# A five-stage model on one core: half of a transform moved between the kernel's quarters, and a gate moved into attention's last sequence

### Which function is being tuned?

```python
h = tok(x)                                   # rows of a table; softmax over 64 clusters @ coarse embedding
h = h + ssm(layernorm(h))                    # K = sum of 16 damped exponentials; y = ifft(fft(u) * fft(K))
h = h + lstm_experts(layernorm(h))           # 8 experts, best 2 by a router
h = h + attention(layernorm(h))              # 8 heads of 64, softmax(q k^T / 8) v, then w_out
h = h + gated_experts(layernorm(h))

def gated_experts(x):
    w = softmax(relu(x @ gw1 + gb1) @ gw2 + gb2)      # over 8 experts
    best = softmax(top2(w))                           # their weights
    return sum(best[e] * (gelu(x @ we1[e] + be1[e]) @ we2[e] + be2[e]) for e in top2)
```

### Which lines change?

In the convolution stage the long sequence of VectorE is cut into pieces that run in another order, with two buffers for logits and shares (the second one in memory that the products use later). The statistics, the square root and the normalization are done for each half of the tiles; ScalarE normalizes both halves (VectorE did the first). K's quarters are turned and transformed as each becomes ready, and unit 0 of the transform stands on TensorE before group 2 of the tiles.

```diff
@@ embed_and_convolve, scalar @@
+            exp_group(0)
+            exp_group(1)
+            for g in range(2):
+                take_turned(g)
+                take_coarse(g)
+                if g == 0:
+                    take_kernel(0)
+            deviation(0)
+            take_kernel(1)
+            normalized(0)
+            exp_group(2)
...
+            deviation(1)
+            normalized(1)
@@ tensor @@
+            kernel_spectrum(0)
+            turn_kernel(1)
+            kernel_spectrum(1)
+            spectrum_of(0)
+            turn_dist(2)
+            coarse(2)
...
+            kernel_spectrum(3)
+            for u in range(1, 4):
+                spectrum_of(u)
@@ vector @@
+            shift_logits(0)
+            shift_logits(1)
+            kernel_product(0)
+            share(0)
+            share(1)
+            kernel_sum(0)
+            kernel_product(1)
+            statistics(0)
+            kernel_sum(1)
+            deviation(0)
+            for g in (2, 3):
+                shift_logits(g)
+                kernel_product(g)
+                share(g)
+                kernel_sum(g)
+            statistics(1)
             dve.wait_ge(kf_ready, 6)
...
-            for t in range(TILES // 2):
-                last = V.tensor_scalar(U[:, t, :], H[:, t, :], mean[:, t:t + 1], var[:, t:t + 1], ALU.subtract, ALU.mult)
-            last.then_inc(u_ready[0], 1)
...
+                    if u == 0 and n == 3:
+                        deviation(1)
```

```diff
+FIRST_NORM = (1, 5, 10, 14, 18)
...
+    tasks[0].append(("moments", 0))
+    tasks[1].append(("rstd", 0))
+    for s in range(EARLY):
+        for kind, later in ("norm", 0), ("turn_norm", 3), ("take", 4), ("hidden", 5), ("relu", 6), ("logits", 8), ("score", 8):
+            tasks[FIRST_NORM[s] + later].append((kind, s))
+    for kind, at in ("scores_shift", 27), ("scores_exp", 27), ("first", 28), ("second", 29), ("gap_exp", 29), ("share", 31):
+        tasks[at].append((kind, 0))
...
@@ attention @@
-            sequence(SEQS - 1, 1, False, True)
+            sequence(SEQS - 1, 1, False, True, gating=True)
             step(SEQS, 0, 0)
...
+            for kind, j in (("expert", 0), ("expert", 1), ("expert", 2), ("turn", 0), ("turned", 0), ("turn", 1), ("turned", 1), ("out", 0), ("expert", 3), ("turn", 2),
+                            ("turned", 2), ("out", 1), ("turn", 3), ("turned", 3), ("out", 2), ("expert", 4), ("expert", 5), ("expert", 6), ("expert", 7), ("out", 3)):
+                task(kind, j, SEQS - 1, 1)
@@ attention, scalar @@
-            act.wait_ge(gain_ready, 2)
+            act.wait_ge(gate_in, 96)
+            A.activation(gate.w1_parts[:, HI, :], gate.w1[:, :], ACT.Copy, scale=W_SCALE_ROUTER).then_inc(gate_hi, 1)
+            act.wait_ge(gain_ready, 3)
@@ attention, vector @@
+                if kind == "norm":
...
+                    for c in range(CHUNKS):
+                        t = j * CHUNKS + c
+                        last = V.tensor_scalar(norm[:, j % 2, c, :], H[:, t, :], gate.mean[:, t:t + 1], gate.var[:, t:t + 1], ALU.subtract, ALU.mult)
...
+                    V.tensor_copy(norm_parts[:, j % 2, HI, :], flat).then_inc(norm_hi, 1)
+                    dve.wait_ge(norm_hi, j + 1)
+                    V.tensor_tensor(norm_parts[:, j % 2, LO, :], flat, norm_parts[:, j % 2, HI, :], ALU.subtract).then_inc(norm_lo, 1)
+                if kind == "take":
+                    dve.wait_ge(norm_turned, j + 1)
+                    V.tensor_copy(XT[:, j, :, :].rearrange("p a n -> p (a n)"), norm16).then_inc(xt_ready, 1)
...
+                if is_last(b):
...
+                    V.tensor_copy(op_last[:, HI, :, here], O[:, p, :, here]).then_inc(last_hi, 1)
+                    dve.wait_ge(last_hi, h + 1)
+                    V.tensor_tensor(op_last[:, LO, :, here], O[:, p, :, here], op_last[:, HI, :, here], ALU.subtract).then_inc(last_lo, 1)
@@ gated_experts @@
-GATE_GROUPS = ((0, 1, 2), (3, 4, 5), (6, 7))
-TURN_UNIT = {3: 3, 7: 4, 11: 5, 29: 6, 33: 7}
-SHIFT_UNIT, PICK_UNIT, SHARE_UNIT = {16: 1, 38: 2}, {18: 1, 40: 2}, {23: 1, 45: 2}
+GATE_GROUPS = ((0, 1, 2, 3, 4), (5, 6, 7))
+TURN_UNIT = {5: 5, 9: 6, 13: 7}
+SHIFT_UNIT, PICK_UNIT, SHARE_UNIT, ROWS_UNIT = 19, 21, 26, (1, 28)
...
-            turn(0)
-            turn(1)
-            gate_hidden(0)
-            turn(2)
             up(0)
-            gate_logits(0)
-            gate_hidden(1)
             up(1)
-            gate_logits(1)
-            gate_hidden(2)
-            gate_logits(2)
```

More of the change, by code:

```diff
@@ L217, in _ @@
                 nc.scalar.activation(Krn[:, w, :], bank[:, 0, :], ACT.Copy).then_inc(kf_ready, 1)
[L218 to L224, removed]
+            exp_group(0)
[9 more added lines that the diff above has]
+            exp_group(2)
+            take_turned(2)
+            take_coarse(2)
+            kernel_spectrum(0)
+            take_kernel(2)
+            exp_group(3)
+            take_turned(3)
+            take_coarse(3)
+            take_kernel(3)
+            kernel_spectrum(1)
+            deviation(1)
+            normalized(1)
         @block.tensor
@@ L229, in _, with turn_dist @@
             pe.wait_ge(cw_in, 48)
-            for g in range(GROUPS):
+            Uv = U[:, :, :].rearrange("p (b c) d -> p b c d", c=CHUNKS)
+            def turn_dist(g):
                 pe.wait_ge(dist_ready, g + 1)
@@ L243, in _, with turn_kernel, kernel_spectrum, spectrum_of @@
                 last.then_inc(coarse_done, 1)
[L244 to L259, removed]
+            def turn_kernel(c):
+                pe.wait_ge(k_ready, c + 1)
+                pe.wait_ge(coarse_in_h, c + 1)
+                nc.tensor.transpose(ps[:, 1, 0:P], K[:, c * P:(c + 1) * P], ident[:, :]).then_inc(kT_psum, 1)
+            def kernel_spectrum(c):
+                pe.wait_ge(kT_ready, c + 1)
+                pe.wait_ge(dft_in, 16)
+                for w in range(2) if c < 2 else (1,):
+                    for s in range(SLOTS):
+                        last = nc.tensor.matmul(ps[:, 3 - w, s * D:(s + 1) * D], fwd[:, c, s * P:(s + 1) * P], KT[:, c, :],
+                                                start=(c == 0 and s == 0), stop=(c == (1, 3)[w] and s == SLOTS - 1), skip_group_check=True)
+                    if c == (1, 3)[w]:
+                        last.then_inc(kf_psum, 1)
+            def spectrum_of(u):
+                half, b, bank = u // 2, u % 2, 4 - 4 * (u % 2)
                 pe.wait_ge(u_ready[half], 1)
+                if u == 1:
+                    pe.wait_ge(kf_ready, 6)
+                    pe.wait_ge(coarse_in_h, GROUPS)
+                    pe.wait_ge(distT_ready, GROUPS)
                 if u >= 2:
@@ L268, in _, with inverse @@
                 last.then_inc(spectrum, 1)
-            pe.wait_ge(inv_in, 16)
-            for half in range(2):
+            def inverse(half):
                 pe.wait_ge(terms_ready, 12 * (3 + half))
@@ L373, in _ @@
[L373 to L379, removed]
+                if q >= 1:
+                    dve.wait_ge(k_ready, q)
@@ new lines, in kernel_product, with kernel_sum, statistics @@
+                own(V.tensor_tensor(prod[:, :, :, :], a, f, ALU.mult))
+            def kernel_sum(q):
+                own.done()
+                V.tensor_reduce(K[:, q * P:(q + 1) * P], prod[:, :, :, :].rearrange("p a r n -> p (a r) n"), AX.X, ALU.add).then_inc(k_ready, 1)
+            def statistics(half):
+                dve.wait_ge(coarse_in_h, 2 * (half + 1))
+                here = half_tiles(half)
+                for t in range(here.start, here.stop):
+                    own(V.bn_stats(stats[:, t, :], H[:, t, :]))
+                own.done()
+                own(V.tensor_tensor(mean[:, here], stats[:, here, 1], stats[:, here, 4], ALU.add))
+                own(V.tensor_tensor(tmp[:, here], stats[:, here, 1], stats[:, here, 4], ALU.subtract))
+                own(V.tensor_tensor(var[:, here], stats[:, here, 2], stats[:, here, 5], ALU.add))
+                own.done()
+                own(V.tensor_scalar(mean[:, here], mean[:, here], 0.5, None, ALU.mult))
+                own.link(V.scalar_tensor_tensor(tmp[:, here], tmp[:, here], 0.25, tmp[:, here], ALU.mult, ALU.mult))
+                V.scalar_tensor_tensor(var[:, here], var[:, here], 1.0 / D, tmp[:, here], ALU.mult, ALU.add).then_inc(var_ready, 1)
@@ L1140, in background_tasks, with attention @@
     tasks[FIRST_MAX + 16].append(("shift", 0))
+    tasks[0].append(("moments", 0))
[5 more added lines that the diff above has]
+        tasks[at].append((kind, 0))
     return tasks
-def attention(nc, H, XT, ident16, d, wp, stats):
+def attention(nc, H, XT, ident16, d, wp, stats, gate, qk, QS):
     with ExitStack() as ctx:
@@ L1185, in attention, with sequence @@
         AHEAD, BEHIND = ("qk", "v", "max", "shift"), ("split", "split_low", "turn", "turned", "out")
+        GATING = ("moments", "rstd", "norm", "turn_norm", "take", "hidden", "relu", "logits", "score", "scores_shift", "scores_exp",
```

(51 more changed lines are left out.)

685 lines of the change are left out of this document (378 added, 307 removed).

### What did one profiled run look like?

The page is one execution under the profiler, slowest core; times in us unless marked ns, Lnnn a source line. Parts: engine busy times, 40 slices in busy tenths (PEclk is TensorE's granted clock), DMA queues, the critical chain, the costliest instruction groups (busy, mean ns, idle before and its releaser), DMA issues. The chain is left out here.

```text
span 1635.3 us, 29886 instructions
## 1 busy us (share of the span) xinstructions
PE 1385.6 (85%) x10956; PEld 767.7 (47%) x10956; DVE 1341.6 (82%) x2303; ACT 1038.6 (64%) x1370; POOL 436.1 (27%) x347
## 2 busy tenths in 40 slices
PE   0477357999999999999999488888988987598998
PEld 0332323444444444444444135555654654366766
DVE  8976769999999999998999667886786773587888
ACT  2120656666666565665666248888887988588886
POOL 7343200000000000000000337766675778230000
PEclk9989589999999999999999669999999999799999
DMA  3001221111011010110110221332033210100000
GB/s 93 16 0 40 81 47 41 30 33 29 25 26 22 25 26 21 26 26 20 26 26 2 69 54 46 70 79 60 22 78 79 48 32 2 54 8 8 14 15 14
DMA packets 64408, 58.61 MB, mean 36 GB/s; under 512 B 10321, under 2 KB 60305, under 8 KB 64273
## 3 DMA queue, kind: packets, MB, share of 16 engines
q1 hardware_dynamic: 63248, 54.64, 14.3%
q0 software_dynamic: 1024, 2.10, 0.5%
HBM read 29.25 MB, written 2.23 MB: 19 GB/s over the span
## 5 line engine op out<-in xcount | busy, mean ns | idle before, releaser
L841 PE MATMUL lstm_ps<-lstm_masked_x,routing_weight_parts 128*128 128x512 f16 x1488 | 362.1, 381 | 25.6 <-DVE lstm_masked_x L980 24.4
L914 ACT ACTIVATE lstm_gates<-lstm_ps,lstm_bias 128x1024 f32<-128x1024 f32 x248 | 272.6, 1108 | 161.7 <-PE lstm_ps L846 150.7
L1410 POOL TENSOR_TENSOR att_prob_parts<-att_prob,att_prob_parts 128x512 f16<-128x512 f32 x256 | 307.7, 1207 | 144.2 <-ACT att_prob_parts L1395 141.4
L846 PE MATMUL lstm_ps<-lstm_hidden_parts,routing_weight_parts 128*128 128x512 f16 x1344 | 326.6, 379 | 0.0
L1394 ACT ACTIVATE att_prob<-att_psS,att_prob_gain 128x512 f32<-128x512 f32 x256 | 189.1, 739 | 76.4 <-PE att_psS L1270 74.9
L841 PEld LDWEIGHTS lstm_ps<-lstm_masked_x,routing_weight_parts 128*128 128x128 f16 x1488 | 143.2, 98 | 194.1 <-DVE lstm_masked_x L980 27.8
L846 PEld LDWEIGHTS lstm_ps<-lstm_hidden_parts,routing_weight_parts 128*128 128x128 f16 x1344 | 131.5, 98 | 158.6
L1403 POOL MEMSET att_k_hi_ones<- 1x4096 f16 x2 | 7.0, 3504 | 738.4 <-POOLq L56 738.4
L1395 ACT ACTIVATE att_prob_parts<-att_psS,att_prob_gain 128x512 f16<-128x512 f32 x256 | 189.5, 740 | 0.0
L1447 DVE TENSOR_REDUCE att_max<-att_psM 128x1 f32<-128x512 f32 x256 | 162.9, 685 | 18.8 <-PE att_psM L1299 17.2
L1340 PEld LDWEIGHTS att_psV<-att_v_ones,att_prob_parts 128*128 128x128 f16 x3072 | 126.7, 99 | 87.8 <-POOL att_prob_parts L1410 40.4
(11 more groups left out here) (309 smaller groups left out, 2212.4 us busy)
## 6 DMA issues: line engine op xcount, KB each, us to landing
lstm_mask<-mask_rows SPq DMA_DIRECT2D x128, 128.0 KB, 3.9
att_q_twice<-att_qk SPq DMA_DIRECT2D x64, 128.0 KB, 2.4
att_k_parts<-att_qk SPq DMA_DIRECT2D x64, 128.0 KB, 2.4
att_q_lo_shift<-att_qk SPq DMA_DIRECT2D x32, 128.0 KB, 2.4
att_k_hi_ones<-att_qk SPq DMA_DIRECT2D x32, 128.0 KB, 2.4
scores_expert_weights<-in_Wi SPq DMA_DIRECT2D x8, 256.0 KB, 4.2
scores_expert_weights<-in_Wh SPq DMA_DIRECT2D x8, 256.0 KB, 4.1
ffn_w<-in_we SPq DMA_DIRECT2D x16, 128.0 KB, 2.4
```

What stands on the lines that cost most here:

```text
L841: last = T.matmul(ps[:, (n - 1) % BANKS, k, :], wp[:, e, a, g * D:(g + 1) * D], xm[:, u % 2, k, b, :], start=x == 0, stop=first and x == 2)
L846: last = T.matmul(ps[:, (n - 1) % BANKS, k, :], wp[:, e, a, GD + g * D:GD + (g + 1) * D], hp[:, e, k, b, :], start=False, stop=x == 2)
L914: A.activation(gates[:, g, :, :], ps[:, (n - 1) % BANKS, :, :], ACT.Tanh if g == CELL else ACT.Sigmoid, bias=bias[:, at:at + 1], scale=1.0 ...
L1410: nc.gpsimd.tensor_tensor(pp[:, n % 4, LO, :], prob[:, n % 4, :], pp[:, n % 4, HI, :], ALU.subtract).then_inc(p_lo, 1)
```

### What were the times without the change?

| | before |
|---|---|
| median of 3 runs | 1638.28 us (1638.28 to 1641.35) |
| the profiled execution: its own time / its span | 1637.13 / 1635.3 us |
| PE busy | 1385.6 us (85%) |
| DVE busy | 1341.6 us (82%) |
| ACT busy | 1038.6 us (64%) |
| POOL busy | 436.1 us (27%) |
| mean granted TensorE clock | 0.947 |
| convolution stage | to about 148 us |
| attention | about 918 to 1401 us |
| gated experts | about 1401 to 1635 us |

### What happened to the run time?

Run time went down by 1.3%.

| | before | after |
|---|---|---|
| median (lowest to highest), 4 runs each | 1639.01 us (1638.28 to 1641.35) | 1616.76 us (1615.8 to 1623.3) |
| ratio | | 0.9874, interval 0.9856 to 0.9893 |
| profiled execution: own time / span | 1637.13 / 1635.3 us | 1615.8 / 1614.0 us |
| mean granted TensorE clock | 0.947 | 0.939 |

The account below looks back on a forecast made before the run. Engines queuing behind one another were taken to bound two places: VectorE in the convolution stage, and the start of the experts after attention. The terms -13 -27 -4 +11 +3 = -30 gave about 1608 us, range 1594 to 1621.

Parts of the forecast that it names:

- Convolution, forecast 13: Convolution stage: VectorE's first product of the transform starts near 84.5 in place of 97.94, 13 us saved.
- 2 to 3 us of new waits: Convolution stage: new waits of VectorE, 2 to 3 us, counted ahead of the transform's first product.
- Start of the experts, forecast 27: Attention's last head to first expert addition: about 22 us in place of 49, so 27 us saved.
- Lighter units, forecast 4: Expert units: two fewer sequences to gate and four fewer table loads give about 4 us more.
- Attention's start, forecast +3: Attention's start: ScalarE waits for six small loads before its first copy at 920.24, costing 3 us.
- The last sequence, forecast +11: Attention's last sequence: ScalarE's added work, some 30 us more on VectorE and slower steps beside GpSimd; growth 11 us.
- about 6 us: Attention's last sequence, ScalarE: five relus, a square root with two table loads, two small exponentials; about 6 us added.
- The rival forecast: Last sequence: VectorE saturates, casts stall GpSimd, 40 us or more growth; convolution gains nothing; about 1645 us; slower 0.03.

### Why was the prediction right in its direction and 8.8 us too low?

The main cause of the measured 22.25 us: two serial pieces became shorter. VectorE reaches the transform's first product at 86.02 in place of 97.94 us, since half of the statistics, the normalization and the first spectrum are done before the last quarter. And the first expert addition comes 24.89 us after attention's last head in place of 49.69, since the gate of five sequences is done by that head, and four experts' weights are split by 1404.7, beside the last heads and the turning of their output. Some 9 us come from lighter expert units. The last sequence of attention gives back 20.6 us and attention's start 4.0. With the convolution stage changed alone the kernel took 1627.23 us, so that stage is worth 11.4 us and the gate, all in all, 10.5.

- **Convolution, forecast 13, measured 12.** The mechanism was right: the product's wait of 8.69 us for the spectrum is gone. The "2 to 3 us of new waits" were 5.9: 3.64 us for the rows of the table (a DMA) and 2.22 us for an exponential behind its table load.
- **Start of the experts, forecast 27, measured 24.8.** The mechanism was right, the size 2 us too much.
- **Lighter units, forecast 4, measured 9.0.** The forecast named two sequences fewer to gate and four table loads fewer, and gave no working for its 4. The loads, 1.28 us each, are ScalarE's, which is busy 81% there; TensorE is busy 95% and lost 53 matmuls, 6.8 us of its time. That TensorE sets this time is read from the trace and was not tried.
- **Attention's start, forecast +3, measured +4.0.** ScalarE waits 4.03 us for six small loads, and every sequence after it starts that much later.
- **The last sequence, forecast +11, measured +20.6 (46.96 and 67.60 us, from the head output three steps before it to its last head output). This is the step that failed.** It was sized as ScalarE's added work, "about 6 us", and some 5 us of allowance for the steps that slow down beside GpSimd. ScalarE's added work was right: 6.5 us up to its last exponential. What the allowance stood for was too small: ScalarE's idle time up to there rose by 13.2 us. It waited 6.5 us for TensorE's scores (1.2 before), 4.62 us for VectorE's gate chain ahead of the exponential of the gap between a token's two best scores, 1.5 us for the inputs of the relus and 1.38 us for VectorE at the square root. VectorE got 28.9 us of work at its shortest durations, as forecast (30), and 14 us on top by which its instructions were stretched beside GpSimd's subtractions.

The total fell inside the forecast range partly by luck: the last sequence gave back 9.6 us more than forecast, the three other pieces were 1 to 2 us worse each, and the expert units gave 5 us more than forecast, for a reason that the forecast had not worked out.

Three edits tried to find one engine whose queue sets the growth, and none made the kernel faster by the medians. With twelve of VectorE's normalizing instructions left out, the last sequence stayed at 68.0 us (67.6 before that edit), and VectorE waited 4.41 us for TensorE instead. With the small exponential of the gap moved two steps later, ScalarE's exponential of step 31 came 4.9 us sooner after that of step 29, but the last head did not (12.0 against 11.6 us after it): in these last 12 us it is VectorE's queue that counts. The last sequence as a whole took 72.3 us in that trace, but 4.3 of the 4.7 us more were there before the first instruction that was moved, so two traces of this kernel can differ by that much without an edit. With the square root and its table loads left out, 4.3 us less for ScalarE, the kernel took 1621.95 us in place of 1616.76: without ScalarE's pause GpSimd ran without a gap, six instructions of VectorE of 0.2 us each took 4.5 us together, and the sequence's first own head output came only 0.6 us sooner. Why the sequence then ended 5.9 us later, no run shows.

GpSimd subtracts there to get the low half of the attention probabilities. With this subtraction cut from 512 columns to 8 in that sequence, VectorE's stretch fell from 19.3 to 0.7 us and the last sequence to 56.95 us; the same cut in a kernel without the gate gives 44.87. The gate then costs 12.1 us, near the forecast 11: up to the last exponential ScalarE has 6.4 us more work and 4.9 us more idle time, 1.39 and 2.91 us of it in two waits for VectorE. With GpSimd's full load the gate costs 20.7. So 12.1 us of the rise is there without GpSimd, and 8.6 us in the traces (7.5 us by the kernels' medians) comes only with its subtractions. Two places show how. VectorE's short instructions wait behind the subtractions, the normalized sequence is late, TensorE waits for it in program order (2.41 us at 1352.67), and the scores and exponentials behind it wait too. And in the last 12 us, where VectorE has no gap, three of its instructions are held for 0.8 to 1.0 us each; from the exponential of step 29 to the last head it is 11.6 us, and 9.0 with 8 columns.

The Trainium skill, "SBUF — State Buffer", section "Who interferes with whom", has the rule: VectorE and GpSimd share one pair of ports, which whoever issues first holds for the whole instruction, and the other "fully blocks". The traces agree in size: with the square root left out, four of the six short instructions beside back-to-back subtractions take 0.86 to 0.97 us longer than in ScalarE's pause, less than one subtraction of 1.16 us. With 8 columns they take no such time. The section also names the forms that take part, two inputs in SBUF or a two-port mode; whether the held instruction with one tile and a constant (1.06 us in place of 0.18) ran in such a mode, no run here shows.

The rival forecast, VectorE saturated and the sequence longer by 40 us, had the right pair of engines and the wrong direction. What grew were VectorE's instructions; GpSimd's 34 took 42.09 us in all after and 41.32 before. Its time was also added up wrongly: 40 us of growth and no gain in the convolution, with the forecast's other terms, give 1650 us and not 1645.

What stays open: how the lower clock (0.88 in that sequence) and the hand-overs share the 8.6 us, which hand-overs count beyond the waits shown, why the length of the last sequence differs from trace to trace, and whether other distances between the gate's steps would hide them. That was not tried. Nor was it tried to load the small parameters later, so what attention's start could give back is the trace's reading alone.

### What carries over to other kernels?

When work is moved into a stretch that two or three engines already fill, price it twice: as work of the engine that paces the stretch, and as short instructions on VectorE beside a busy GpSimd, each of which may last as long as one GpSimd instruction. If an engine that works in program order waits for such a chain, that time comes on top. And a pause of the pacing engine can be useful: check what runs in it before taking it away. Before a longer stretch is put down to an edit, look whether the two traces part before the first instruction that the edit touches.

Price lighter work by the engine that is busy all through that stretch, and follow a wait at the start of a long pipeline to its end before counting it as hidden.

### What did the runs show of the hardware that was not expected?

- A VectorE instruction on 128x24 numbers took 0.17 to 0.20 us alone; while GpSimd subtracted back to back, four of six took 1.04 to 1.16 us, one with a tile and a constant (1342.36, 1.06 us) as much as one with two tiles (1340.02, 1.12 us). The two others started while a held one ended and took 0.17 and 0.19 us.
- GpSimd hardly slowed in turn: 5.80 us for five subtractions in the same stretch, 1.16 us each.
- Leaving out 4.3 us of ScalarE's work did not make the kernel faster: the median is 5 us higher (1621.95 against 1616.76 us). That it is really slower is not shown: the intervals of the two ratios overlap (0.9877 to 0.991 and 0.9856 to 0.9893), and one of the changed kernel's four executions took 1623.3 us.
- Two traces ran the same instructions up to step 29 of the last sequence, agreed up to step 11, and were 4.3 us apart at step 29.
- The granted clock was 1.00 in the last sequence before, 0.88 after and 0.93 with GpSimd's load taken away. TensorE stood from 1338.1 to 1341.57; its 128x512 products took 0.38 us up to 1341.79 and 0.62 us at 1343.51. The clock's two levels are 2.4 and 1.2 GHz, and part of TensorE's longer busy time (52.78 against 38.24 us) is time at the lower one.
